# A three-layer feature-interaction kernel (CIN) in fp32 on one core: a rebuilt prologue, an output stored in parts, and the last chunk's sums in another PSUM bank

### What does this kernel compute?

```python
h = x
for i in range(3):
    z = einsum('bhd,bmd,ohm->bod', h, x, W[i].reshape(O, H, F))
    z = relu(z + b[i][None, :, None])
    if i < 2:
        h, direct = z[:, :64, :], z[:, 64:, :]
    else:
        direct = z
    directs.append(direct)
return sum(concat(directs, axis=1), axis=-1)
```

### Which lines change?

Before the loop: W1 is read into a buffer of xhi and is issued by ScalarE after its copy of the first x; the transposed fp32 weights of chunk 0 lie in `v` instead of the last buffer of xlo, so that x of chunk 3 is loaded in the prologue; each group of W1 tiles has a PSUM bank of its own, and they are transposed after layer 0 of chunk 0. Chunk 0's units go A, Q, P, C, S, R instead of P, A, Q, R, C, S; A's products lie in `prod0`, C's in `sums`. hb of chunk 2 is copied by ScalarE rather than spread by DMA. GpSimd makes the second pair product (`product16`) after R of chunk 1 instead of before P. At the end: chunk 127 accumulates in z0, the transposes come before the last layer 2 sum, four copies are shared by two engines, and the output is stored in two parts beside four small stores of the last slab's column.

```diff
-        w1raw = prod0[:, :, :].rearrange("p t n -> p (t n)")
+        w1raw = xhi[:, 1, :, :].rearrange("p t n -> p (t n)")
...
-        w1T32 = xlo[:, BUFS - 1, :, :].rearrange("p t n -> p (t n)").rearrange("p (t o) -> p t o", o=O)
+        w1T32 = v[:, :, :].rearrange("p t n -> p (t n)").rearrange("p (t o) -> p t o", o=O)
+        firstC = sums[:, 0:2 * C].rearrange("p (t n) -> p t n", n=C)
...
+        def store_last(engine, s):
+            row = B - (SLABS - s) * BUFS * CB
+            dst = out[row:row + BUFS * CB, O:O + 1].rearrange("(k b) a -> k (b a)", b=CB)
+            engine.dma_start(dst, z2s[Q * s:Q * s + BUFS, :], allow_slow_non_contiguous=True).then_inc(s_out, 16)
...
-                if 1 <= c < NC - 1:
+                if 2 <= c < NC - 1:
...
-                if c == 0:
-                    sp.wait_ge(s_used["S"], 1)
-                    sp.wait_ge(s_wl, 2)
-                    load_lo(BUFS - 1, BUFS - 1)
...
+                    if i == 0:
+                        sp.wait_ge(s_used["R"], 1)
+                        sp.wait_ge(s_wl, 2)
...
             load_lo(1, 1)
+            sp.wait_ge(s_wrot, 3)
             load_hi(1, 1)
             sp.wait_ge(s_xps, 2)
...
                 copy_rows(c, 0, s_rows)
+            load_lo(3, 3)
             sp.wait_ge(s_rows, 16 * BUFS)
             for c in range(BUFS, 2 * BUFS - 1):
                 repeat_rows(c)
             chunks(step)
...
             sp.dma_start(z2c[0:last, :], z2rows[0:last, :]).then_inc(s_z2c, 16)
+            sp.wait_ge(s_otc, 5)
+            sp.dma_start(rows[0:last, :, :], outT[0:last, :, :]).then_inc(s_out, 16)
+            sp.dma_start(rows[last:NC, :, 0:O], outT[last:NC, :, 0:O]).then_inc(s_out, 16)
             sp.wait_ge(s_z2s, NG)
-            for s in range(SLABS):
-                sp.dma_start(z2c[last + BUFS * s:last + BUFS * s + BUFS, :],
-                             z2s[Q * s:Q * s + BUFS, :]).then_inc(s_z2c, 16)
-
-            sp.wait_ge(s_otc, 5)
-            sp.dma_start(out.rearrange("(p j) o -> p j o", j=CB), outT[:, :, :]).then_inc(s_out, 16)
-            sp.wait_ge(s_out, 16)
+            for s in range(0, SLABS, 2):
+                store_last(sp, s)
+            sp.wait_ge(s_out, 16 * (2 + SLABS))
...
-                if pairs:
+                if pairs and c > 1:
                     product16(i + 1)
...
+                if c == 1:
+                    product16(1)
                 low("Q", c)
...
-
-        def bank_tiles(g, a, b):
-            return TBANKS[g % 2][:, P * a:P * b].rearrange("p (t o) -> p t o", o=O)
-
-        BANKS = [z1[:, :], dp[:, 0, :], h1[0][:, :], h1[1][:, :]]
+        TBANKS = {"w0": z1[:, :], "w16": dp[:, 0, :], 3: z1[:, :], 2: dp[:, 1, :], 0: uz[:, :], 1: h1[1][:, :]}
+        GORDER = (3, 2, 0, 1)
+
+        def bank_tiles(g):
+            return TBANKS[g].rearrange("p (t o) -> p t o", o=O)
+
+        BANKS = [dp[:, 0, :], dp[:, 1, :], h1[0][:, :], h1[1][:, :]]
 
...
+                mm = nc.tensor.transpose(TBANKS["w0"][:, P * t:P * t + P],
                                          w0rot[:, 4 * t:4 * t + 4, :].rearrange("o r i -> o (r i)"), ident[:])
             mm.then_inc(s_tr, 1)
+            pe.wait_ge(s_wrot, 2)
             for k in range(BUFS):
...
                     pe.wait_ge(s_r0, c)
                 if c == 0:
+                    pe.wait_ge(s_trc, 1)
+                    pe.wait_ge(s_p0h, 1)
+                else:
+                    pe.wait_ge(s_p0, c + 1)
+                for t in range(T0):
+                    if c == 0 and t == 2:
...
-                    nc.tensor.matmul(z0[:, :], w0T[:, t, :], prod0[:, t, :], start=(t == 0), stop=False)
                 if k < 2:
                     pe.wait_ge(s_l16, i + 1)
...
+                    else:
+                        moving = prod1[:, t, :]
                     mm = nc.tensor.matmul(z1[:, :], w1T32[:, t, :], moving,
                                           start=first and t == FIRST[n], stop=last and t == FIRST[n] + COUNT[n] - 1)
                 mm.then_inc(s_used[n], 1)
 
             def unit(n, c, first=False, last=False):
                 pe.wait_ge(s_lo[n], c)
...
                 c = BUFS * i + k
                 later = i >= 1
                 if c == 0:
-                    unit32("P", first=True)
-                    unit32("A")
+                    unit32("A", first=True)
+                    unit32("Q")
+                    unit32("P")
                     layer0(1, 1, 0)
-                    unit32("Q")
-                    unit32("R")
                     unit32("C")
-                    unit32("S", last=True)
+                    unit32("S")
+                    unit32("R", last=True)
                     layer0(2, 2, 0)
                     return
-                pe.wait_ge(s_z1r, c)
+                if c < NC - 1:
+                    pe.wait_ge(s_z1r, c)
+                else:
+                    pe.wait_ge(s_r0, NC)
                 if c == 1:
                     pe.wait_ge(s_wl, 2)
                 unit("A", c, first=True)
...
                     layer0(c + 2, (k + 2) % BUFS, i + (k + 2) // BUFS)
 
             layer0(0, 0, 0)
-            pe.wait_ge(s_trc, 2 + GROUPS)
+            pe.wait_ge(s_wrot, 3)
+            for g in GORDER:
+                transpose_w1(g)
             chunks(step)
             layer2_u(NS - 1, NG - 1, SLABS - 1)
-            layer2_sum(NG - 1)
 
             pe.wait_ge(s_sum, NC)
             sv = sums[:, :].rearrange("o (p j) -> o j p", j=CB)
...
                 for j in range(4):
...
         def _(act):
...
                     act.wait_ge(s_p1["Q"], c)
+                if c == 1:
...
-                    act.wait_ge(s_hbs, 48 * (c - 1))
+                if c == 1:
+                    act.wait_ge(s_p1["R"], 1)
+                if c >= 3:
+                    act.wait_ge(s_hbs, 48 * (c - 2))
                     nc.scalar.copy(h1[1][:, :], hbs[:, :]).then_inc(s_hb, 1)
...
             def out1(c, k, g):
-                act.wait_ge(s_used["S"], c + 1)
...
                     act.wait_ge(s_u, g)
+                z = z1 if c < NC - 1 else z0
...
                     for q in range(3):
                         second16(0, q)
                     return
-                cast("P", c)
-                cast_dp("A", c)
-                cast("R", c)
-                if k == 2 and s == 0 and (i >= 1):
-                    out2(g - 1)
-                out1(c - 1, (k - 1) % BUFS, i + (k - 1) // BUFS)
+                if c == 1:
+                    cast_dp("A", 1)
+                    cast("P", 1)
+                    act.wait_ge(s_w, 16 * 4)
+                    out1(0, 0, 0)
+                    cast("R", 1)
...
 
             for half in range(2):
                 act.dma_start(w0raw[H * half:H * half + H, :], W0[H - H * half:O - H * half, :]).then_inc(s_w0, 16)
-            act.dma_start(w1raw, W1).then_inc(s_w1, 16)
             for half in range(2):
                 act.dma_start(b0s[H * half:H * half + H, :],
-                              b0[H - H * half:O - H * half].rearrange("(o a) -> o a", a=1)).then_inc(s_w, 16)
+                              b0[H - H * half:O - H * half].rearrange("(o a) -> o a", a=1)).then_inc(s_b0, 16)
+            copy_x(0)
+            act.dma_start(w1raw, W1).then_inc(s_w1, 16)
+            act.wait_ge(s_tr, 1)
+            nc.scalar.copy(w0T[:, :, :].rearrange("p t o -> p (t o)"), TBANKS["w0"]).then_inc(s_trc, 1)
+            act.wait_ge(s_tr, 2)
+            nc.scalar.copy(w16c[:, :, :], bank_tiles("w16")).then_inc(s_trc, 1)
+            round16(0)
+            act.wait_ge(s_w1, 16)
+            nc.scalar.copy(doubled(2)[:, :, F:2 * F], w1v(1)).then_inc(s_w1d, 1)
+            act.wait_ge(s_b0, 32)
+            out0(0, 0)
+            copy_ha(0, 0)
+            for n, g in enumerate(GORDER):
+                act.wait_ge(s_tr, n + 3)
+                nc.scalar.copy(w1T32[:, 4 * g:4 * g + 4, :], bank_tiles(g)).then_inc(s_trc, 1)
+            copy_x(1)
+            act.wait_ge(s_trc, 2 + GROUPS)
+            copy_hb(0)
+            nc.scalar.copy(w1Th[:, :, :], w1T32).then_inc(s_wh, 1)
...
-            act.wait_ge(s_w1, 16)
-            for r in range(2):
-                nc.scalar.copy(doubled(2)[:, :, F * r:F * r + F], w1v(1)).then_inc(s_w1d, 1)
...
-            copy_x(0)
-            for g in range(GROUPS):
-                act.wait_ge(s_tr, g + 3)
-                nc.scalar.copy(w1T32[:, 4 * g:4 * g + 4, :], bank_tiles(g, 0, 4)).then_inc(s_trc, 1)
-            act.wait_ge(s_trc, 2 + GROUPS)
-            nc.scalar.copy(w1Th[:, :, :], w1T32).then_inc(s_wh, 1)
-            act.wait_ge(s_w, 16 * 6)
-            round16(0)
-            out0(0, 0)
-            copy_ha(0, 0)
-            copy_hb(0)
-            copy_x(1)
             chunks(step)
             out1(NC - 1, BUFS - 1, NS - 1)
+            act.wait_ge(s_z2c, 16)
+            last = LOAD * (NG - 1)
+            nc.scalar.copy(outT[0:last, :, O:O + 1],
```

(175 more changed lines are left out.)

2 lines of the change are left out of this document (removed).

### Where does the old version spend its time?

One profiled execution on the slowest core, in us unless ns is written; L12 is line 12 of the kernel. 1 busy time (PEld: TensorE's weight loads), 2 busy tenths in 40 slices (PEclk: granted clock), 3 DMA queues, 4 the chain that ended last, 5 costly groups with the idle time before them and its releaser, 6 DMA issues.

```text
span 1973.2 us, 23773 instructions
## 1 busy us (share of the span) xinstructions
PE 1933.9 (98%) x7512; PEld 1381.4 (70%) x7512; DVE 1857.7 (94%) x1340; ACT 1615.2 (82%) x1811; POOL 1851.7 (94%) x584
## 2 busy tenths in 40 slices
PE   5899999999999999999999999999999999999997
PEld 2577777677777777777767777777776777777775
DVE  6799999999999999999999999999999999999996
ACT  4688888888888888888888888888888888888885
POOL 1799999999999999999999999999999999999996
PEclk8899999999999999999999999999999999999999
DMA  8889888888888898888888988889888988888862
GB/s 191 194 199 204 196 200 188 205 198 199 202 190 197 202 204 196 189 200 198 202 198 193 202 197 201 193 198 204 200 193 199 201 195 198 196 192 205 198 158 56
DMA packets 287869, 381.30 MB, mean 193 GB/s; under 512 B 109504, under 2 KB 109504, under 8 KB 287488
## 3 DMA queue, kind: packets, MB, share of 16 engines
q1 hardware_dynamic: 286832, 378.20, 84.6%
q10 hardware_dynamic: 912, 1.59, 0.3%
HBM read 345.53 MB, written 17.84 MB: 184 GB/s over the span
## 4 chain that ended last, share of the span: by engine, by line
PE 89%; POOL 3%; SPq 3%; DMA 1%; ACT 1%; issue 1%; DVE 1%; ACTq 0%; DVEq 0%; POOLq 0%
PE z L442 65%; PE z L415 21%; POOL prodl L348 3%; PE uz L453 1%; PE z L423 1%; SPq L233 1%; DMA hbs<-direct 1%; ACT prodh L516 0%; SPq L217 0%; SPq L226 0%; PE uz L459 0%; SPq L213 0%; DMA x_chunks<-in_r_x_dram 0%; SPq L221 0%; POOL pairA L343 0%
## 5 line engine op out<-in xcount | busy, mean ns | idle before, releaser
L348 POOL TENSOR_TENSOR prodl<-prod,prodh 128x2048 fp32r<-128x2048 f32 x508 | 1768.2, 3516 | 56.3 <-ACT prodh L516 52.0
L516 ACT CAST prodh<-prod 128x2048 fp32r<-128x2048 f32 x508 | 752.8, 1482 | 128.6 <-DVE prod L697 123.7
L442 PE MATMUL z<-prodh,w1Th 128*128 128x512 f32 x2032 | 798.9, 393 | 9.8 <-ACT direct L572 7.3
L442 PE MATMUL z<-prodl,w1Th 128*128 128x512 f32 x2032 | 793.1, 390 | 0.0
L442 PE MATMUL z<-prodh,w1Tl 128*128 128x512 f32 x2032 | 792.7, 390 | 0.0
L442 PEld LDWEIGHTS z<-prodh,w1Th 128*128 128x128 f32 x2032 | 382.7, 188 | 151.2 <-issue 41.8
L415 PE MATMUL z<-prod,w0T 128*128 128x512 f32 x1024 | 460.1, 592 | 0.7 <-ACT xlo L636 0.7
L442 PEld LDWEIGHTS z<-prodh,w1Tl 128*128 128x128 f32 x2032 | 382.5, 188 | 81.2
L442 PEld LDWEIGHTS z<-prodl,w1Th 128*128 128x128 f32 x2032 | 382.4, 188 | 78.0
L715 DVE TENSOR_TENSOR prodl<-dp,prodh 128x1024 fp32r<-128x1024 f32 x254 | 309.8, 1220 | 65.7 <-ACT prodh L521 65.7
L415 PEld LDWEIGHTS z<-prod,w0T 128*128 128x128 f32 x1024 | 193.6, 189 | 195.8 <-issue 185.0
(11 more groups left out here) (75 smaller groups left out, 784.8 us busy)
## 6 DMA issues: line engine op xcount, KB each, us to landing
xlo<-x_chunks SPq DMA_DIRECT2D x512, 256.0 KB, 7.2
xhi<-x_chunks SPq DMA_DIRECT2D x512, 256.0 KB, 4.5
x<-x_chunks SPq DMA_DIRECT2D x512, 64.0 KB, 2.0
hbs<-direct SPq DMA_DIRECT2D x252, 64.0 KB, 2.4
hbs<-direct SPq DMA_DIRECT2D x126, 128.0 KB, 2.5
x_chunks<-in_r_x_dram SPq DMA_DIRECT2D x132, 64.0 KB, 7.7
xa<-x_chunks SPq DMA_DIRECT2D x128, 64.0 KB, 4.8
xb<-x_chunks SPq DMA_DIRECT2D x128, 64.0 KB, 4.7
```

Of the source, the lines that this page charges most:

```text
L348: nc.gpsimd.tensor_tensor(prodl[:, tiles(n), :], prod1[:, tiles(n), :], prodh[:, tiles(n), :].bitcast(F32), ALU.subtract).then_inc(s_lo[n], 1)
L442: mm = nc.tensor.matmul(z1[:, :], w, p, start=first and t == FIRST[n] and m == 0, stop=last and t == FIRST[n] + COUNT[n] - 1 and m == len( ...
L516: nc.scalar.copy(prodh[:, tiles(n), :], prod1[:, tiles(n), :]).then_inc(s_hi[n], 1)
```

### What were the times without the change?

| what | before |
|---|---|
| median of 3 runs | 1976.0 us (1975.23 to 1977.01) |
| the profiled execution | 1974.96 us, its span 1973.2 us |
| busy TensorE / VectorE / ScalarE / GpSimd | 98% / 94% / 82% / 94% |
| chain that ended last | TensorE 89%, GpSimd 3%, issue of the SyncE queue 3%, the rest 5% |
| TensorE in 20 to 30 us | busy 3.87 us, granted clock 0.77 |
| TensorE in 30 to 40 us | busy 10.00 us, granted clock 0.71 |
| TensorE in 70 to 80 us | busy 5.30 us, granted clock 0.83 |
| TensorE in 900 to 1000 us | busy 100.00 us, granted clock 1.00 |

### What did the forecast say?

TensorE was taken as never idle and at full clock in the middle, so only chunk 2's start and what follows the last unit count: 1976.0 - 7 (start) - 2.5 (end) = 1966.5 us, range 1960 to 1971.5.

### What happened to the run time?

Run time went down by 0.64%.

The changed kernel takes 1963.76 us (1962.4 to 1964.63), the kernel before, beside it, 1976.33 us; the ratio is 0.9936, 95% interval [0.9924, 0.9949]. It is 12.6 us faster. The profiled execution took 1962.4 us, its span is 1960.6 us.

The account below looks back on a forecast made before the run.

Parts of the forecast that it names:

- then chunk 2 stood behind hb's spread: Before chunk 2: hb's spread, landed at 71.8 us (62.25 + 9.53), held up chunk 2 and the casts and outputs behind it.
- Chunk 2's start: Start of chunk 2's units: at about 70 to 72 us instead of 78.47, taken as a gain of 7 us.
- chunk 3's spread: At the start: the spread for chunk 3 is still a DMA and loses one us of the gain.
- GpSimd's order: Chunk 1: with the second pair product moved behind R, GpSimd gains about 3 us and ends near 65.
- some 2 us earlier: Chunk 0: its units, at 29.88 us before, begin some 2 us earlier through A's shorter product first and an earlier first x.
- stay the same: From chunk 0's units to chunk 1: TensorE's own work does not change.
- The end: After the last unit: z2's 3.5 us DMA hop goes, the last layer 2 sum waits behind sixteen transposes; gain 2.5 us.
- The other PSUM bank for the last chunk: Last chunk: the other bank gives next to nothing, since GpSimd's low parts pace that chunk.
- The strongest way to the other side: Start: W1, issued after the first x, lands late, chunk 0's units begin 8 us later; with the end's 2.5 kept, 1981.5 us.

### Why was the prediction right in its time, and which steps of it were not?

**The main cause is x of chunk 3, loaded in the prologue instead of behind chunk 0.** With that alone added to the kernel before, it took 1969.37 us against 1975.87, 6.5 us of the 12.6; with that alone undone in the changed kernel it took 1971.22 against 1963.76, 7.5 us lost. The traces say the same: chunk 3's units began at 95.69 us before and at 85.64 in the changed kernel; with this x early alone they began at 89.70, and with it late in the changed kernel at 94.79, so that without it all other changes of the start brought 0.9 us. Its load could not be issued before chunk 0 was through, since chunk 0's fp32 weights lay in its buffer. VectorE, which does chunk 3's layer 0 product ahead of chunk 2's products, waited 8.32 us for it, and with it ScalarE, GpSimd and TensorE (4.70 us idle before chunk 2).

**The step that failed: "then chunk 2 stood behind hb's spread".** The spread is the three DMAs by which the kernel before copies hb over the partitions; ScalarE now does this copy itself for chunk 2. The prediction read the step off the chain of waits, where the spread of 9.53 us ended last, and took ScalarE's own copy as the cure, with the early x in half a sentence. With the spread of chunk 2 removed alone the kernel took 1975.45 us against 1975.87 (ratio 0.9996, interval [0.9987, 1.0006]). VectorE's product of P had ended at 70.8 us before, for want of the late x; in that run it ended at 70.4, and the freed ScalarE could cast it at 70.46 instead of 72.40, only 2 us earlier. Chunk 2 began 1.3 us earlier in the trace (77.16 us). And the spread was itself late because of that load: with x early and the spread kept, it released ScalarE at 67.46 instead of 71.88, issued at nearly the same time. What is not shown is that ScalarE's own copy is worth nothing in the changed kernel: with x early and the spread kept, ScalarE had written out chunk 1's bank, for which chunk 2's units wait, only at 74.01 us, and in the changed kernel at 70.42, just ahead of the 70.48 at which they begin. No run keeps the spread there.

**Chunk 2's start: 70 to 72 us forecast, 70.48 measured.** The prediction's sum took 7 us for the start, and it was 8.0. The 1 us that it deducted for chunk 3's spread was not lost as a wait: TensorE stood idle for less than 0.1 us from there up to 100 us. As the step above failed, this start came out right in part by luck: each wait was taken away by the change, whichever of them counted.

**A term was missing: 2.1 us in chunk 2.** Before, its 48 matmuls took 13.56 us behind 4.70 us of idle TensorE, with a granted clock of 0.82 from 80 to 90 us: up to 83.3 us they started 0.43 us apart, then 0.23. After, they took 11.48 us (9.83 + 1.65) at 1.00. The sum moved a start and forgot that the wait had made the work behind it slower. The Trainium skill (TensorE: Matmul & The Clock Gate, Part 1: The HAM clock gate) says that the array's clock is halved or full by how busy TensorE has been of late; the rows agree, as every run that stood still before chunk 2 took 12.8 to 13.9 us for these matmuls, and none of the others more than 11.5.

**GpSimd's order was right, its size in part by luck.** With the second pair product moved behind R, the prediction had GpSimd gain 3 us and end chunk 1 near 65. It ended at 64.9 (67.9 before), and with the pair product put back ahead of P the kernel took 1966.65 us, 2.9 us more. That wait had been for the pairs of x, landed at 52.8, while P's cast lay ready at 50.6. But put back, it moved GpSimd's end only to 66.5: 1.6 of the 3 us are its doing, and the rest is that the pairs were there 1.4 us earlier (51.45) in the rebuilt prologue. Chunk 2's units began 2.9 us later all the same (73.33): TensorE waited 3.52 us for P's first low part, and its granted clock was 0.80 and 0.86 in the 20 us from 50 on, against 1.00.

**Chunk 0 "some 2 us earlier" was 0.8 us, and TensorE's work from there did not "stay the same".** x of chunk 0 held its layer 0 until 17.5 us (before: 17.1), and W1, later by design, was ready just in time. But chunk 1's first unit began 3.6 us earlier, at 51.34 instead of 54.90. From 20 to 30 us, ahead of chunk 0's units, TensorE was busy for 8.65 us instead of 3.87, and from 30 to 40 its granted clock was 1.00 instead of 0.71.

Added one after another, the changes of the start moved chunk 3's first unit like this (one trace each): x of chunk 3 early, from 95.69 to 89.70 us; the spread of hb gone as well, to 89.33; the rebuilt prologue and chunk 0's new order, to 87.89; the pair product moved, to 85.64. That is 6.0, 0.4, 1.4 and 2.3 us of the 10.1. In another order the shares would be others.

**The end was over-sized: 2.5 us forecast, 1.6 in the traces, 1.8 with the end alone changed (1974.07 us against 1975.87).** The main output is issued 5.2 us after the end of TensorE's last unit (9.2 before), but z2 is ready later, 6.7 us after that unit instead of 5.3, behind sixteen transposes, and each of two queues then needs 2.5 us to issue two stores. The packets after the last unit rose from 176 to 673, those under 512 B from 48 to 304: the four stores make 256 pieces of 4 bytes. (Another 256, of between 512 B and 2 KB, are new as well.) The Trainium skill (DMA: Bandwidth & Descriptors, Rules for kernel authors) says that a last dimension that is not contiguous becomes one descriptor per element; the 256 more packets under 512 B agree.

**The other PSUM bank for the last chunk gave nothing, as forecast.** From the end of chunk 126's units to the end of the last unit it is 1.83 + 11.53 = 13.36 us before and 0.96 + 12.40 = 13.36 after: TensorE starts sooner and waits for GpSimd's low parts later.

**The strongest way to the other side did not come.** W1, loaded only behind the first x, might have begun chunk 0's units 8 us later and brought 1981.5 us; they began 0.8 us earlier.

The gain forecast was 9.5 us, the gain measured 12.6. The start was under-sized by 3.1 (8.0 + 2.1 against 7), the end over-sized by 0.9 (1.6 against 2.5), and 1.0 us between chunk 3 and the last unit was not forecast, nor is it shown to be the change's: that stretch took 1863.0 to 1866.5 us in the eight profiled executions, 1864.0 before and 1863.0 after; the three add up to 3.2, which is the difference of 3.1 within rounding.

### What carries over to other kernels?

The chain of waits shows the wait that ended last, not the one that it pays to remove: look at every engine that idles ahead of the same point, and remove the waits in your head together and singly. A change that gives nothing alone may still be needed once the wait beside it is gone. A load issued late delays what is issued behind it too, so ask of a slow transfer what stood ahead of it. When a stall of TensorE goes, count the clock of the work behind it as well as the stall.

### What did the runs show that I had not expected?

- The spread of hb (three transfers, two of 64 KB and one of 128 KB) held ScalarE to 71.88 us when eight issues of 256 KB went out ahead of it, and to 67.46 when four did, though it was issued at 60.82 and 60.20.
- TensorE's wait ahead of chunk 2 and the 48 matmuls behind it: 4.70 us and 13.56 us in the kernel before, 3.90 and 13.52 with hb's spread removed, 4.88 and 13.94 with x late again, 5.30 and 12.76 with the end alone changed; no wait and 10.89 with x early alone.
- The two waits ahead of chunk 2 looked additive and were not: removing the one at the end of the chain gave 0.4 us of 1975.9, within the spread of the runs, the other alone 6.5, and both 6.7.
- Early x of chunk 3 was worth 6.0 us at chunk 3's first unit when added to the kernel before, and 9.1 when taken out of the changed one, where the other waits were gone (in time 6.5 and 7.5; the profiled execution of the latter run was 1.8 us above its median).
